# A graph network's first layers: edge matrix times features on two array halves, and the edge fetch spread over three stages

**Profiler page.** One profiled execution on the slowest core, in us unless ns is written; L12 is line 12 of the kernel. 1 busy time (PEld: TensorE's weight loads), 2 busy tenths in 40 slices (PEclk: granted clock), 3 DMA queues, 4 the chain that ended last, 5 costly groups with the idle time before them and its releaser, 6 DMA issues. The chain is left out here.

```text
span 2987.9 us, 38722 instructions
## 1 busy us (share of the span) xinstructions
PE 2355.5 (79%) x8098; PEld 1039.7 (35%) x8099; DVE 2193.7 (73%) x3661; ACT 1715.6 (57%) x6713; POOL 1429.0 (48%) x1220
## 2 busy tenths in 40 slices
PE   1888888677465999765888889998998998899850
PEld 0444444244343555331333333333333332333320
DVE  7999994322033554014999999999999999999966
ACT  0777772000011111106888888888888888888823
POOL 3000000476633000007777777777777777777503
PEclk9999998786766999875888877888778888788875
DMA  1000000223335444201222222222222222222213
GB/s 18 0 0 0 0 0 3 59 85 86 91 101 171 140 148 142 94 18 21 69 66 75 66 84 70 66 75 66 84 71 66 75 66 74 77 69 66 70 67 94
DMA packets 122372, 201.38 MB, mean 67 GB/s; under 512 B 55271, under 2 KB 76664, under 8 KB 116448
## 3 DMA queue, kind: packets, MB, share of 16 engines
q1 hardware_dynamic: 84320, 170.52, 16.5%
q0 software_dynamic: 38016, 30.45, 6.1%
HBM read 72.73 MB, written 128.17 MB: 67 GB/s over the span
## 5 line engine op out<-in xcount | busy, mean ns | idle before, releaser
L1481 POOL DMA_INDIRECT hs<-h_table,gix x880 | 1130.4, 1285 | 359.7 <-issue 249.7
L1574 ACT ACTIVATE e<-wps,hs 128x32 f32<-128x32 f32 x5632 | 1020.8, 440 | 182.8 <-PE wps L1505 141.6
L1505 PE MATMUL wps<-w_edge,ef 18*128 18x512 f32 x1760 | 629.3, 798 | 212.8 <-DVE e L1611 103.8
L1527 PE MATMUL slot_sums<-e,ident 128*128 128x512 f32 x1408 | 746.2, 679 | 9.4 <-DVE e L1676 7.0
L1527 PEld LDWEIGHTS slot_sums<-e,ident 128*128 128x128 f32 x1408 | 289.0, 216 | 487.5 <-issue 446.4
L1505 PEld LDWEIGHTS wps<-w_edge,ef 18*128 18x128 f32 x1760 | 176.7, 224 | 620.4 <-ACT e L1574 258.6
L358 PE MATMUL acc<-q_hot,lo_hot 128*128 128x400 bf16 x1200 | 306.4, 337 | 48.8 <-DVE q_hot L337 47.0
L375 ACT CAST edges<-acc 128x400 f32 x600 | 293.7, 492 | 59.4 <-PE acc L362 33.0
L1611 DVE TENSOR_TENSOR e<-wps,hs 128x2048 f32<-128x2048 f32 x132 | 301.6, 2285 | 23.7 <-PE wps L1505 22.9
L337 DVE TENSOR_SCALAR q_hot<-qcol,qT 128x400 bf16<-128x400 bf16 x1200 | 293.4, 316 | 10.3 <-PE acc L362 10.0
L456 POOL DMA_INDIRECT got<-in_edge_rows,ix x224 | 225.1, 1005 | 100.7 <-issue 53.4
(11 more groups left out here) (327 smaller groups left out, 2062.2 us busy)
## 6 DMA issues: line engine op xcount, KB each, us to landing
rows_state<-states SPq DMA_DIRECT2D x44, 1280.0 KB, 4.6
rows_shift<-shifts SPq DMA_DIRECT2D x44, 640.0 KB, 3.0
edges_order<-got SPq DMA_DIRECT2D x56, 256.0 KB, 2.6
got_order<-edges_order SPq DMA_DIRECT2D x56, 256.0 KB, 2.9
ef_order<-efT SPq DMA_DIRECT2D x56, 256.0 KB, 3.0
ef<-ef_order SPq DMA_DIRECT2D x44, 320.0 KB, 2.9
hs<-h_table,gix POOLq DMA_INDIRECT x880
msg<-m_parts SPq DMA_DIRECT2D x10, 480.0 KB, 5.0
```

The lines of the kernel that those rows point to most:

```text
L1481: nc.gpsimd.indirect_dma_start(out=hs[u][:, s, :], out_offset=None, in_=d["h_table"], in_offset=bass.IndirectOffsetOnAxis(ap=gix[u][:, s:s ...
L1505: nc.tensor.matmul(wps[:, bank, :], ef[u][k:k + KM, g * P:(g + 1) * P], w[k:k + KM, :], start=True, stop=True).then_inc(a_mult, 1)
L1527: ins = nc.tensor.matmul(sums[:, g % 2, :], ident[:, :], e[u][:, g * SLOTS + c, :], start=(c == 0), stop=(c == SLOTS - 1))
L1574: ins = nc.scalar.mul(e[u][:, s, at], wps[:, bank, at], hs[u][:, s, f:f + 1])
```

**Old kernel.**

| | us |
|---|---|
| median of 3 runs (2988.87 to 2990.21) | 2989.76 |
| the profiled execution | 2989.63 |
| its span, first to last instruction | 2987.9 |
| TensorE busy in the span | 2355.5 (79%) |
| VectorE busy | 2193.7 (73%) |
| ScalarE busy | 1715.6 (57%) |
| GpSimd busy | 1429.0 (48%) |
| `layer0`, from 549.7 to 830.9 | 281 |
| `layer1_nodes`, from 830.9 to 955.0 | 124 |
| `layer1_sum`, from 955.0 to about 1191 | 236 |

**Task.**

```python
deg_inv_sqrt = jnp.where(deg > 0, jax.lax.rsqrt(jnp.maximum(deg, 1e-12)), 0.0)
norm = deg_inv_sqrt[row] * deg_inv_sqrt[col]
def gcn_layer(h, W, b):
    h = h @ W
    msg = norm[:, None] * h[row]
    agg = jax.ops.segment_sum(msg, col, num_segments=N)
    return agg + b
h = jax.nn.relu(gcn_layer(x, W1, b1))
h = jax.nn.relu(gcn_layer(h, W2, b2))
return gcn_layer(h, W3, b3)
```

**Patch.** Fetch first. It gets three buffers, takes its indices from `start` itself instead of a copy, and is spread over three stages: 23 turns in `layer0`, 15 in `layer1_nodes` (three a round) and 18 in `layer1_sum`. In `layer1_sum`, GpSimd also issues the stores, and the buffers lie in the second half of `msg_parts`; SyncE loads that half after six of the first seven chunks, when all turns are stored. The indices of those turns wait in the 16 spare columns of `edges`, since `start` is gone by then.

In `layer0`, addresses are constants and the source tile is the outermost loop, so all chunks of a pass grow together. Passes 1 and 3 (`beside`) put chunks 0 to 3 on columns 0 to 63 of the array and chunks 4 to 6 on columns 64 to 127. Pass 2 (`second`) puts two parts of each chunk on all 128 columns, as before, and the third part of two neighbouring chunks on the two halves. The split goes by groups of 7 tiles, so pass 2 begins with the first group. The second layer comes out transposed: the weights are stationary, the chunk of `agg` moves, the bias comes through `bias2` and `rootT` as a further product (the scale by a node's degree is taken out, so the bias is multiplied by its root), ScalarE takes the maximum, and the third layer can use the result as it stands. In `layer1_sum` TensorE's chunks are written out instead of looped.

```diff
-FETCH0 = GORDER // TURN // 2 - 5
+FETCH0, FETCH1 = 23, 38
+FRONT = (CHUNKS + 1) // 2
+BACK = CHUNKS - FRONT
 class Fetch:
+    ROOMS = 3
-        nc.gpsimd.tensor_copy(self.ix[v][:, :], self.start[:, bass.ds(i * (2 * TURN) + v * TURN, TURN)]
-                              ).then_inc(self.y_idx, 1)
-        pool.wait_ge(self.y_idx, i * 2 + (v + 1))
+    def gather(self, pool, turn, index, got):
+        v = turn % self.ROOMS
+        self.wait_room(pool, v, turn)
         for g in range(TURN):
...
+    def store(self, eng, turn, got):
+        v = turn % self.ROOMS
+        eng.wait_ge(self.gathered[v], 16 * TURN * (turn // self.ROOMS + 1))
+        if turn > FETCH1:
+            eng.wait_ge(self.kept, 16 * (turn - FETCH1))
+        eng.dma_start(self.edges_order[turn * P:(turn + 1) * P, :], got[v][:, :, :].rearrange("p g n -> p (g n)")
+                      ).then_inc(self.kept if turn >= FETCH1 else self.stored[v], 16)
...
 def layer0(nc, io, keep, d, sem, fetch):
-                times_edges(pe, nc, acc, [lo], edges, c_agg)
+                def beside(k):
+                    for n in range(FRONT):
+                        ins = nc.tensor.matmul(acc[0:HID0, n, 0:CW], parts[:, k, 0:HID0], edges[:, k, cw(n)],
+                                               start=(k == 0), stop=(k == TILES - 1))
+                        if n < BACK:
+                            ins = nc.tensor.matmul(acc[HID0:P, n, 0:CW], parts[:, k, 0:HID0], edges[:, k, cw(FRONT + n)],
+                                                   start=(k == 0), stop=(k == TILES - 1))
...
+                def second(k):
+                    for n in range(0, CHUNKS, 2):
+                        both = range(n, min(n + 2, CHUNKS))
+                        def two_parts():
+                            for a in both:
+                                ins = nc.tensor.matmul(acc[:, a, 0:CW], parts[:, k, 0:2 * HID0], edges[:, k, cw(a)],
...
+                        for a in both:
+                            low = (a - n) * HID0
+                            nc.tensor.matmul(acc[low:low + HID0, a, 0:CW], parts[:, k, 2 * HID0:3 * HID0],
+                                             edges[:, k, cw(a)], start=False, stop=False)
+                        if k:
+                            two_parts()
...
+                def second_layer(n):
+                    nc.tensor.matmul(acc[0:HID0, n, 0:CW], w2[:, :], agg[:, cw(n)], start=True, stop=False)
+                    for t in range(n * CW // P, ((n + 1) * CW - 1) // P + 1):
+                        a, e = max(n * CW, t * P), min((n + 1) * CW, (t + 1) * P)
+                        ins = nc.tensor.matmul(acc[0:HID0, n, a - n * CW:e - n * CW], bias2[:, t, :],
+                                               rootT[:, a - t * P:e - t * P], start=False, stop=((n + 1) * CW <= (t + 1) * P))
...
-                v.add(nc.vector.memset(parts[:, :, :], 0.0))
+                v.add(nc.vector.reciprocal(root[:, :], dis))
+                v.add(nc.vector.tensor_tensor(dis2[:, :], dis, dis, ALU.mult))
+                v.add(nc.vector.memset(parts[:, :, 3 * F:HID0], 0.0))
...
 def layer1_sum(nc, io, keep, d, sem, fetch):
-                for f in range(2):
-                    sp.dma_start(parts[:, f, :, :, :], d["msg"][f]).then_inc(m_load[f], 16)
+                sp.dma_start(parts[:, 0, :, :, :], d["msg"][0]).then_inc(m_load[0], 16)
...
+                with sp.Fori(1, SECOND) as n:
+                    chunk(0, n)
+                fetch.wait_stored(sp, TURNS_ALL)
+                sp.dma_start(parts[:, 1, :, :, :], d["msg"][1]).then_inc(m_load[1], 16)
+                with sp.Fori(SECOND, CHUNKS) as n:
                     chunk(0, n)
...
+            @block.gpsimd
+            def _(pool):
+                for turn in range(FETCH1, TURNS_ALL):
+                    fetch.gather(pool, turn, left, room)
+                    if turn > FETCH1:
+                        fetch.store(pool, turn - 1, room)
+                fetch.store(pool, TURNS_ALL - 1, room)
```

More of the change, by code:

```diff
@@ L478, in edge_groups, with wait_stored @@
+    def wait_stored(self, eng, turns):
+        for v in range(self.ROOMS):
+            self.wait_room(eng, v, turns)
 def edge_groups(nc, io, keep, d, sem):
@@ L690, in _ @@
                                  ).then_inc(c_w, 16)
[L691 to L695 removed]
+                for turn in range(FETCH0):
+                    fetch.store(sp, turn, fetch.got)
+                sp.wait_ge(c_w, 16 * LOADS)
             @block.gpsimd
             def _(pool):
[L699 to L700 removed]
@@ L701, in _, with evacuate @@
-                with pool.Fori(1, FETCH0) as i:
-                    for v in range(2):
-                        fetch.gather_again(pool, i, v)
+                for turn in range(FETCH0):
+                    fetch.gather(pool, turn, fetch.index, fetch.got)
             @block.scalar
             def _(act):
+                def evacuate(count, rows, n):
+                    act.wait_ge(c_agg, count)
+                    nc.scalar.activation(agg[0:rows, cw(n)], acc[0:rows, n, 0:CW], ACT.Copy).then_inc(c_evac, 1)
@@ new lines, in _ @@
+                pe.wait_ge(c_parts, 2 + NG)
+                for n in range(CHUNKS):
+                    pe.wait_ge(c_evac, PASS1 + n + 1)
+                    second_layer(n)
+                    if n and n % 2 == 0:
+                        pe.wait_ge(c_relu, n)
+                        third_layer(n // 2 - 1)
+                pe.wait_ge(c_relu, CHUNKS)
+                third_layer(NG - 1)
+                for g, tiles in enumerate(GROUP_TILES):
+                    pe.wait_ge(c_parts, 3 + NG + g)
+                    for k in tiles:
+                        beside(k)
@@ L978, in layer1_sum, with left @@
         y_turned, y_evac, y_copied, y_masked = (sem("u_" + n) for n in "turned evac copied masked".split())
+        lent = parts[:, 1, :, :, :].rearrange("p t a n -> p (t a n)")
+        words = 2 * TURN * SLOTS * KE
+        room = [lent[:, v * words:(v + 1) * words].bitcast(F32).rearrange("p (g n) -> p g n", g=TURN)
+                for v in range(fetch.ROOMS)]
+        def left(g):
+            at, k = divmod(g - FETCH1 * TURN, W // 2)
+            return edges[:, at, COLS + 2 * k:COLS + 2 * k + 2].bitcast(I32)
         def chunks(eng, f, do):
@@ L1051, in _ @@
                     pe.wait_ge(m_load[f], 16)
-                    chunks(pe, f, lambda j: chunk(f, j))
+                    for j in range(f * CHUNKS, (f + 1) * CHUNKS):
+                        chunk(f, j)
             @block.scalar
```

296 lines of the change are left out of this document (156 added, 140 removed).

**Estimate beforehand.** The fetch on GpSimd was taken to set the end of `layer0`, 44 us after its arithmetic. Terms -108.5 (`layer0`), +1.7 (`layer1_nodes`) and +8.3 (`layer1_sum`) sum to -98.5: 2989.6 to 2891 us, range 2858 to 2940.

**Outcome.** Change in run time: -3.5%.

The changed kernel takes **2883.83 us** (median; 2882.36 to 2886.75), the kernel before 2989.98 (2984.97 to 2991.34) beside it: a ratio of **0.9649, 95% interval 0.9638 to 0.9659**. The forecast was 2891, range 2858 to 2940. The profiled execution took 2884.51 us, with a span of 2882.8.

| stage, and where its end is read | before | after | difference | forecast |
|---|---|---|---|---|
| start of `layer1_nodes` (VectorE's first operation) | 830.89 | 722.69 | -108.2 | -108.5 |
| `layer1_nodes`, to SyncE's first load of `msg_parts` | 124.1 | 122.0 | -2.1 | +1.7 |
| `layer1_sum`, to TensorE's last product of the sum | 236.2 | 242.7 | +6.5 | +8.3 |
| the rest of the span | 1796.7 | 1795.4 | -1.3 | 0 |
| sum | | | -105.1 | -98.5 |

The account below looks back on a forecast made before the run.

Parts of the forecast that it names:

- What bounds the kernel: End of `layer0`: the fetch on GpSimd sets the stage's end; arithmetic takes 237 us, the stage 281.
- Start and pass 1: `layer0`: start 2.0 us shorter, pass 1 from 559.2 to 580.4, two column halves fully overlapping at 18.9 us plus 2.3.
- the second rival: Passes of `layer0`: column halves do not run at once, 42.5 us more, 2934 us; chance 0.18.
- Pass 2: `layer0`: 52.0 us of products plus 23 for 100 array round trips at 0.23 (bounds 0 and 0.31), ending at 667.3.
- the rival of free changes: Pass 2 of `layer0`: switching between full array and halves costs nothing, 23 us less, 2868 us; chance 0.25.
- Second and third layers: `layer0`, after pass 2: 24.6 us at full clock, to 691.9; about 36 at 1.2 GHz as upper bound.
- Pass 3: `layer0`, last pass over the edge matrix: 18.9 us plus 1.0, ending at 711.8.
- The end of the layer: `layer0` after pass 3: evacuation 0.9, small products 6, VectorE 2.2, then 1.4 to the next stage at 722.3.
- `layer1_nodes`: Third store per round adds 1.7 us at the stage's end (bounds 0 and 5).
- `layer1_sum`: TensorE stops 10 us before edge turn 26, less 1.8 for an earlier first turn: +8 us (bounds -2 and +25).
- the store on GpSimd: `layer1_sum`: each store issued by GpSimd takes 1.25 us, like a gather (0.38 to 2.2), over 18 turns.
- The slower rival: `layer1_sum`: GpSimd stores of 6.7 us or more erase the gain; 3013 us at 8 us each; chance 0.04.

Follow-up runs that it names:

- either part alone: Old `layer0` arithmetic with only the new fetch: 2950.43 us, ratio 0.9871; new arithmetic with the fetch's old 46 and 10 turns: 2950.82 us, ratio 0.9879.
- both runs on the stop: Changed kernel with 31, 15 and 10 fetch turns: 2880.81 us; changed kernel with a semaphore for each lent buffer: 2881.72 us.
- the order by groups: Changed kernel, pass 2 taking half-width and full-width products together per seven source tiles, 2 round trips instead of 100: 2866.55 us, ratio 0.9596.
- the halves apart: Changed kernel, passes 1 and 3 taking, per seven source tiles, all upper-half products, then all lower-half ones: 2905.12 us, ratio 0.9724.

**Why the prediction came out as it did.**

- *What bounds the kernel*: right. With either part alone the stage ends near 788, by the arithmetic or by the fetch.
- *Start and pass 1*: pass 1 began at 558.2 (forecast 559.2), two halves at once in full. The doubt of the second rival is settled: apart, they cost 18 us in the stage.
- *Pass 2*: 0.226 us a round trip against 0.23, end at 665.6 against 667.3. That the price came so close is in part luck, as it was set by choice between 0 and 0.31. This was the boldest term, taken from f32 products of another stage, and the rival of free changes falls: 98 trips fewer are 22 us.
- *Second and third layers*: missed. They took 29.3 us (665.60 to 694.86), not 24.6. The step that failed is the choice of the clock: I took 2.4 GHz for all of it and 1.2 only as a bound, while the rows show 23 of the 29 us at 0.51. The earlier trace rows had shown it for this very place. At the full clock a chunk took 1.80 us, not 2.2, and seven tiles of the third layer 1.87 (671.02 to 672.89), so by these rows both layers would have taken some 20 us there (an estimate): the lower clock cost 9 us or so, and terms taken too large hid half of it. Pass 3 begins at the lower clock too and took 1.4 us longer than forecast; the start came 1.0 us earlier. The end of the layer was shorter than forecast (6.7 us from pass 3's last product to the next stage, not 10.5), so that the agreement of 722.3 with 722.69 is in part luck, misses that cancel.
- *`layer1_nodes`*: the third store of a round did cost 1.8 us at the end (9.66 from the last message store to the next stage, 7.86 before), as forecast. But two of its rounds were 1.5 to 3 us shorter, at a higher clock, which nothing in the forecast foresaw. Two were shorter with the old arithmetic and the new fetch too, and in both runs on the stop; one was in six other runs here, and none in the order by groups. What decides it stays open.
- *`layer1_sum`*: the stop came, in its place, ended by a load, but at 5.87 us instead of 10. The term that was mis-sized is the store on GpSimd: it makes a turn 0.60 us longer, not 1.25, so that a turn takes 5.6 us and not 6.25, on 18 turns 12 us less. Against it stand 6 us between the last turn and the load (the last store waited 6.99 us and landed 3.4 behind its issue, where two landings of 2.6 were taken) and 1.5 us between the load and TensorE (11.4, not 9.9): together 4 us less. The clock behind the stop (1.8 us) stands in no term. That the stage came within 2 us of its forecast is again in part misses that cancel.
- *The slower rival* had GpSimd's store at 6.7 us or more; at 0.60 it was far away.

Of the 6.6 us between forecast and profiled execution, 3.8 are `layer1_nodes`, 1.8 `layer1_sum` and 1.3 the stages behind, less 0.3 in `layer0`.

**What to carry to other kernels.**

Where two streams of work meet at a barrier, the gain of shortening one ends at the other; price both, and look for the part of the longer one that can live in a stage with an idle engine. When products of different array widths are mixed, order them so that widths change rarely: here 98 round trips were 22 us in a pass of 79, a fifth of what the whole change brought, for nothing but the order of the loops. And a wait put ahead of a big load on a queue has two prices, the wait itself and the load's place before what follows; moving the wait's cause away leaves the second.

**What the runs showed that I had not expected.**

- A product for one half of the array starts ahead of products for the other half that stand before it in the program: three of them in the rows of the halves apart (563.42 against 563.60 to 563.98). Neighbours need not alternate strictly to run at once.
- Two column halves cost nothing to each other: 0.189 us a slot, alone or shared, though both read the same 128 rows of `edges` at different columns.
- GpSimd issues a plain store of 128 rows in 0.60 us, right behind a gather, and goes on after 0.30; an indirect gather takes 0.94 + 0.30.
- TensorE's granted clock went from 1.00 to 0.51 in the small f32 products of the second and third layers while the engine was busy 22.54 of 23 us, and TensorE's clock in the second round of `layer1_nodes` was 0.75 or 0.89 for the same 50 products in different kernels.
